# A graph-attention layer: the steps at which a side chain's pieces stand, and the engine that normalises the last quad

### What does this kernel compute?

```python
e = h_src @ attn_w[0, :IN_DIM] + h_dst @ attn_w[0, IN_DIM:] + attn_b[0]
e = jnp.where(e >= 0, e, NEG_SLOPE * e)
m = h_src @ proj_w[:, :IN_DIM].T + efeats @ proj_w[:, IN_DIM:].T
e_max = jax.ops.segment_max(e, dst, num_segments=n_nodes)
e_exp = jnp.exp(e - e_max[dst])
denom = jax.ops.segment_sum(e_exp, dst, num_segments=n_nodes)
alpha = e_exp / denom[dst]
z = jax.ops.segment_sum(alpha[:, None] * m, dst, num_segments=n_nodes)
out = jnp.concatenate([nfeats, z], axis=1) @ apply_w.T + apply_b
...
x = _layernorm(x + relu(out), axis=-1)
```

### What does the change do?

The pieces of the side chain stand at other steps, on DVE at a step's end rather than its beginning (n is q - NQ):

| piece | engine | step before | step after |
|---|---|---|---|
| destinations, `o_key` | DVE | 2, beginning | 0, end |
| transposes of features | PE | 4 | 0 |
| key row | PE | 3 | 1 |
| copies `o_vt`, `o_xt` | ACT | 4 | 1 |
| mask, wall, rows | DVE | 4, beginning | 2, end |
| products | PE | 5 | 2 |
| logits | DVE | 6, beginning | 3, end |
| logit row | PE | 6 | 4 |
| maximum | DVE | 7, beginning | 5, end |
| exponential | ACT | 7 | 5 |
| weighting | DVE | 8, beginning | 6, end |
| sum over edges | PE | 8 | 7 |
| residual and moments | DVE | 9, beginning | 8, end |
| scale (`o_ln`, `o_rstd`) | ACT | 9 | 9 |
| output `o_out` | DVE | 10, beginning | 11, end |

At step NQ + 10 ACT normalises quad NQ - 3 ahead of the scales (`ln_var`, `rstd`) of the last two quads; the last quad, NQ - 1, is normalised by DVE at the end of step NQ + 11.

```diff
         s_ln = sem("s_ln")
         s_shift = sem("s_shift")
         s_norm = sem("s_norm")
+        s_norm_last = sem("s_norm_last")
         s_store = [sem(f"s_store{i}") for i in range(3)]
 
 
...
                 m = q - 13
                 if is_quad(m):
                     slot = (j - 13) % 3
-                    sp.wait_ge(s_norm, m + 5)
+                    if isinstance(m, int) and m == NQ - 1:
+                        sp.wait_ge(s_norm_last, 1)
+                    else:
+                        sp.wait_ge(s_norm, m + 5)
                     if isinstance(m, int) and m == NQ - 1:
                         for w in range(NW - 4 * (NQ - 1)):
                             g = 4 * m + w
...
 
                         act.wait_ge(s_setup, 1)
                         nc.scalar.copy(src_now[:, j // 6, :], src_col[:, bass.ds((q + 7) * 4, 24)]).then_inc(s_src, 1)
-                if is_pair_step(q, j):
+                def scales():
+
                     t, at = i * 6 + (j - 12) // 2, (j - 12) % 4
                     act.wait_ge(s_var, t * 3 + 3)
                     nc.scalar.activation(ln_var[:, at:at + 2, :], var64[:, at:at + 2, :], ACT.Ln,
                                          bias=eps_col[0:PW, :], scale=1.0 / F).then_inc(s_ln, 1)
-                if is_pair_step(q, j):
                     act.wait_ge(s_ln, t * 2 + 1)
                     nc.scalar.activation(rstd[:, at:at + 2, :], ln_var[:, at:at + 2, :], ACT.Exp,
                                          scale=-0.5).then_inc(s_ln, 1)
-                if is_quad(m):
+
+                def normalise():
+
                     act.wait_ge(s_shift, i * 6 + (j - 13) // 2 + 1)
                     slot, n = slot_round(j, i, 13, 3)
                     act.wait_ge(s_store[slot], 16 * n)
...
                                                     bias=shift[:, (j - 13) % 4, b:b + 1],
                                                     scale=rstd[:, (j - 13) % 4, b:b + 1])
                     last.then_inc(s_norm, 1)
+
+                if isinstance(q, int) and q == NQ + 10:
+                    normalise()
+                    scales()
+                else:
+                    if is_pair_step(q, j):
+                        scales()
+                    if is_quad(m) and not (isinstance(q, int) and m == NQ - 1):
+                        normalise()
                 if is_batch_step(q, j, 3):
                     k = i * 3 + (j - 6) // 4
                     act.wait_ge(s_soft, k * 6 + 3)
                     ge(act, s_col, k)
                     nc.scalar.activation(weight[:], shifted[:], ACT.Exp).then_inc(s_exp, 1)
-                if isinstance(q, int) and q == NQ + 4:
+                if isinstance(q, int) and q == NQ + 1:
                     act.wait_ge(s_o_tr, 1)
                     nc.scalar.copy(o_vt[:].rearrange("p t e -> p (t e)"), o_vt_ps)
                     nc.scalar.copy(o_xt[:].rearrange("p t e -> p (t e)"), o_xt_ps).then_inc(s_o_cp, 1)
-                if isinstance(q, int) and q == NQ + 7:
+                if isinstance(q, int) and q == NQ + 5:
                     act.wait_ge(s_o_max, 1)
                     nc.scalar.activation(o_weight[:], o_drop[:], ACT.Exp).then_inc(s_o_exp, 1)
                 if isinstance(q, int) and q == NQ + 9:
...
                 if isinstance(q, int) and q == 2 * RING - 1:
                     for n in range(1, 6):
                         where(done, n)
-                if isinstance(q, int) and NQ + 2 <= q:
-                    crowded_edges(q - NQ)
-
                 def variance(n):
 
                     if not is_pair_step(q, j):
...
                 moments(6, 8)
                 split(3)
                 batch(5)
+                if isinstance(q, int) and q == NQ + 11:
+                    slot, n = slot_round(j + 1, i, 13, 3)
+                    dve.wait_ge(s_shift, NQ // 2)
+                    dve.wait_ge(s_store[slot], 16 * n)
+                    for b in range(8):
+                        last = nc.vector.tensor_scalar(out_sb[:, slot, b, :], r_sb[:, (NQ - 1) % 4, b, :],
+                                                       rstd[:, (NQ - 1) % 4, b:b + 1],
+                                                       shift[:, (NQ - 1) % 4, b:b + 1], ALU.mult, ALU.add)
+                    last.then_inc(s_norm_last, 1)
+                if isinstance(q, int) and NQ <= q:
+                    crowded_edges(q - NQ)
             quads(dve, step, NQ - 1 + 13)
 
 
```

More of the change, by code:

```diff
@@ L816, in step @@
                     last.then_inc(s_h, 1)
-                if isinstance(q, int) and q == NQ + 3:
+                if isinstance(q, int) and q == NQ + 1:
                     pe.wait_ge(s_parts, 4 * NQ)
@@ L822, in step @@
                     last.then_inc(s_o_key_row, 1)
-                if isinstance(q, int) and q == NQ + 4:
+                if isinstance(q, int) and q == NQ:
                     pe.wait_ge(s_cp, NQ)
@@ L832, in step @@
                     last.then_inc(s_o_tr, 1)
-                if isinstance(q, int) and q == NQ + 5:
+                if isinstance(q, int) and q == NQ + 2:
                     pe.wait_ge(s_o_cp, 1)
@@ L845, in step @@
                     last.then_inc(s_o_prod, 1)
-                if isinstance(q, int) and q == NQ + 6:
+                if isinstance(q, int) and q == NQ + 4:
                     pe.wait_ge(s_o_logit, 1)
@@ L850, in step @@
                     last.then_inc(s_o_logit_row, 1)
-                if isinstance(q, int) and q == NQ + 8:
+                if isinstance(q, int) and q == NQ + 7:
                     pe.wait_ge(s_ycp, NQ)
@@ L1083, in crowded_edges @@
             def crowded_edges(n):
-                if n == 2:
+                if n == 0:
                     dve.wait_ge(s_o_dst, 16 * OT)
@@ L1092, in crowded_edges @@
                                           ).then_inc(s_o_key, 1)
-                elif n == 4:
+                elif n == 2:
                     dve.wait_ge(s_o_key_row, 1)
@@ L1108, in crowded_edges @@
                     nc.vector.tensor_scalar(o_row_i[:], o_last[:], float(NO_NODE), None, ALU.add)
-                elif n == 6:
+                elif n == 3:
                     dve.wait_ge(s_o_prod, 1)
@@ L1116, in crowded_edges @@
                                           ).then_inc(s_o_logit, 1)
-                elif n == 7:
+                elif n == 5:
                     dve.wait_ge(s_o_logit_row, 1)
@@ L1122, in crowded_edges @@
                     nc.vector.tensor_tensor(o_drop[:], o_leaky[:], o_max[:], ALU.subtract).then_inc(s_o_max, 1)
-                elif n == 8:
+                elif n == 6:
                     dve.wait_ge(s_o_exp, 1)
@@ L1128, in crowded_edges @@
                     nc.vector.tensor_copy(o_yw[:, :, F], o_weight[:]).then_inc(s_o_yw, 1)
-                elif n == 9:
+                elif n == 8:
                     dve.wait_ge(s_o_z, 1)
@@ L1142, in crowded_edges @@
                     last.then_inc(s_o_var, 1)
-                elif n == 10:
+                elif n == 11:
                     dve.wait_ge(s_o_ln, 2)
```

### What does the profiler show before the change?

The page is one execution under the profiler, slowest core; times in us unless marked ns, Lnnn a source line. Parts: engine busy times, 40 slices in busy tenths (PEclk is TensorE's granted clock), DMA queues, the critical chain, the costliest instruction groups (busy, mean ns, idle before and its releaser), DMA issues.

```text
span 709.5 us, 20958 instructions
## 1 busy us (share of the span) xinstructions
PE 603.9 (85%) x5192; PEld 546.1 (77%) x5192; DVE 596.9 (84%) x3016; ACT 446.3 (63%) x1284; POOL 459.7 (65%) x481
## 2 busy tenths in 40 slices
PE   4136799997999999989989998999999999996730
PEld 2036688886999899989979998988899899994630
DVE  4445489999999899989989998998999899999750
ACT  0001225775678678767867876876877687876571
POOL 0677777777777777777777777777677777700001
PEclk9557899999999999999999999999999999998765
DMA  0445754655666566666666666666566566632120
GB/s 16 46 97 83 171 116 90 153 132 121 137 150 157 138 150 154 150 135 157 159 147 139 158 147 139 161 144 162 132 151 155 135 164 141 158 91 53 39 53 24
DMA packets 201318, 88.74 MB, mean 125 GB/s; under 512 B 80867, under 2 KB 193847, under 8 KB 201240
## 3 DMA queue, kind: packets, MB, share of 16 engines
q1 hardware_dynamic: 186200, 72.57, 41.8%
q0 software_dynamic: 15040, 15.40, 12.8%
HBM read 62.01 MB, written 25.92 MB: 124 GB/s over the span
## 4 chain that ended last, share of the span: by engine, by line
PE 46%; DVE 25%; issue 12%; ACT 7%; DMA 4%; SPq 3%; POOL 1%; DVEq 1%; ACTq 0%; POOLq 0%
PE bank L809 9%; PE bank L755 8%; PE bank L813 8%; PE bank L760 7%; ACT out_sb L681 5%; DVE stats L1237 5%; DVE hot L1204 4%; PE bank L794 4%; PE bank L798 4%; PE bank L806 3%; DVE y L1247 3%; DMA x_sb<-in_x 2%; DVE r_sb L1220 2%; SPq L497 2%; ACT xt_sb L662 1%
## 5 line engine op out<-in xcount | busy, mean ns | idle before, releaser
L587 POOL DMA_INDIRECT v_sb<-in_x,src_now x448 | 437.3, 976 | 141.0 <-issue 130.2
L681 ACT ACTIVATE out_sb<-r_sb,shift,rstd 112x64 f32<-112x64 f32 x896 | 308.1, 429 | 2.5 <-DVE shift L1196 2.5
L660 ACT COPY vt_sb<-bank 96x512 f32<-96x512 f32 x112 | 65.1, 581 | 207.2 <-PE bank L798 202.1
L813 PE MATMUL bank<-y,hot 128*112 128x128 f32 x896 | 177.5, 281 | 20.7 <-DVE hot L1204 20.6
L809 PE MATMUL bank<-node_w,xt_sb 128*112 128x128 f32 x896 | 185.6, 290 | 0.0
L813 PEld LDWEIGHTS bank<-y,hot 128*112 128x112 f32 x896 | 132.2, 182 | 24.0 <-DVE hot L1204 24.0
L809 PEld LDWEIGHTS bank<-node_w,xt_sb 128*112 128x112 f32 x896 | 130.4, 181 | 25.8 <-issue 25.8
L1237 DVE BATCH_NORM_STATS2 stats<-r_sb 112x6 f32<-112x64 f32 x896 | 145.5, 204 | 1.0
L1204 DVE TENSOR_SCALAR hot<-order,pair_col,alpha 128x112 f32<-128x112 f32 x448 | 121.8, 343 | 19.9 <-issue 19.1
L755 PE MATMUL bank<-edge_w,vt_sb 96*128 96x128 f32 x896 | 124.2, 283 | 16.6 <-ACT xt_sb L662 8.8
L755 PEld LDWEIGHTS bank<-edge_w,vt_sb 96*128 96x128 f32 x896 | 112.5, 197 | 21.0 <-ACT xt_sb L662 12.4
(11 more groups left out here) (236 smaller groups left out, 526.5 us busy)
## 6 DMA issues: line engine op xcount, KB each, us to landing
x_sb<-in_x SPq DMA_DIRECT2D x111, 224.0 KB
out<-out_sb SPq DMA_DIRECT2D x111, 224.0 KB
pair_b<-pair_scratch SPq DMA_DIRECT2D x112, 112.0 KB
v_sb<-in_x,src_now POOLq DMA_INDIRECT x448
v_sb<-in_edge_attr SPq DMA_DIRECT2D x448, 16.0 KB
first_row<-first_scratch SPq DMA_DIRECT2D x1, 240.0 KB, 4.2
margin_row<-margin_scratch SPq DMA_DIRECT2D x1, 240.0 KB, 6.4
dst_rows_i<-in_dst SPq DMA_DIRECT2D x1, 195.3 KB
```

The source lines that it names most:

```text
L587: pool.indirect_dma_start(out=v_sb[:, j % VRING, w, 0:F], out_offset=None, in_=x, in_offset=bass.IndirectOffsetOnAxis(ap=src_now[:, j // 6 ...
L681: last = nc.scalar.activation(out_sb[:, slot, b, :], r_sb[:, (j - 13) % 4, b, :], ACT.Identity, bias=shift[:, (j - 13) % 4, b:b + 1], scal ...
L813: last = nc.tensor.matmul(h[0:PW, at:at + 2 * F], hot[:, (j - 9) % 2, w, :], y2[:, (j - 9) % RING, w, :, 0:F], start=False, stop=(w == 3))
```

### How fast was the old version?

| | |
|---|---|
| median of 3 runs | 717.41 us |
| profiled execution's own time | 711.1 us |
| its span in the trace | 709.5 us |
| PE busy | 603.9 us (85%) |
| DVE busy | 596.9 us (84%) |
| ACT busy | 446.3 us (63%) |
| GpSimd busy | 459.7 us (65%) |
| last quad but one has `hot` made (DVE) | at 672.82 us |
| last normalising operation of ACT ends | at 695.26 us |
| second scatter issued by GpSimd | at 699.87 us |

### What did the forecast say?

VectorE (DVE) was taken to pace the last thirteen steps, stopping for side-chain answers. 5.9 - 1.1 + 2.7 - 0.4 = 7.1 us, rounded to 7, takes 717.4 to about 710.4 us, range 706.5 to 714.0.

### Did it help?

The kernel now needs 1.2% less time.

With the change the kernel takes 707.55 us (median of 4 runs, 705.82 to 711.32); the kernel before, run beside it, 717.94 us. The ratio is 0.988 (95% interval 0.9832 to 0.9928), that is 8.6 us (5.2 to 12.1) less; the two medians by themselves lie 10.4 us apart. Ratios compare fast runs only, and in the second turn of the experiments three of the 13 runs of the kernel before were slow.

The account below looks back on a forecast made before the run.

Parts of the forecast that it names:

- The two parts of the sum: In the last thirteen steps: 4.8 us gained from the moved side chain and 2.3 us from the new end.
- All four stops go, the DVE work itself stays.: On DVE in the last thirteen steps: stops of 2.12, 1.34, 0.90 and 1.50 us vanish, together 5.86 us; its work remains.
- 1.1 us come back as one more wait for ACT.: Near step 119: `r_sb` waits once more for ACT to free its buffer, giving back about 1.1 us.
- The counter-case of about 719 us: Six odd steps each wait 1.06 us more, DVE's last quad waits for quad 108's store: 8.5 us back; no separate chance.
- The end saves 2.7 us net on ACT.: Behind the scales: 5.4 us off ACT's stretch, less some 2.7 us because quad 109 delays the scales.
- The last stores lose 0.4 us, and the stores' and the scatter's tail stays as it was.: At the end: last stores queue behind quad 110's store, one issue of about 0.4 us; the tail behind is unchanged.

### Why was the prediction right, and where a step of it missed?

**The main cause.** The kernel became faster, by 8.6 us (5.2 to 12.1), because DVE no longer stops for the answers of the side chain. In the trace of the kernel before DVE stood still for 2.12 us ahead of `o_logit`, 1.34 ahead of the row's `o_wall`, 0.90 ahead of `o_rcp` and 1.50 ahead of `o_out`; after the change none of these stops is there, and the stretch from the `hot` of step 112 to the last `var` fell from 51.06 to 44.88 us. With the chain moved alone the kernel took 710.19 us, a ratio of 0.9897, and its tail (from that `hot` to the first scatter) was 57.06 us, against 56.92 with the whole change and 63.06 before. It is the step between question and answer that does it, and not the earlier place: with DVE's pieces where the change puts them, but three of TensorE's answers made in the step in which they are fetched, DVE stopped for 4.72 and 2.81 us (the longer one in part because TensorE ran at 0.50 of its clock there), the tail was 64.25 us, and the time was that of the kernel before (718.27 us, ratio 0.9996).

**The forecast of 710.4 us, range 706.5 to 714.0.** The time of 707.55 us lies within the range. The two parts of the sum, 4.8 us from the chain and 2.3 from the end, were not what the traces show: 6.18 and about 0. That their sum of 7 still came near the 6.14 us of the traces is luck, one error of 1.4 us against another of 2.3 the other way. Of the chances, the larger one (0.53) was on a change within 1% and 0.43 on over 1%; measured were 1.2%, with an interval of 0.7 to 1.7 that holds both.

**"All four stops go, the DVE work itself stays."** Right: 5.86 us of brackets are gone, and a fifth of 0.18 us ahead of `o_yw` (the weighted products) with them.

**"1.1 us come back as one more wait for ACT."** DVE can fill a buffer of `r_sb` only when ACT has normalised the quad that used it. The direction was right, the size too large. `r_sb` waited 0.16, 0.44 and 1.06 us for its buffer before, and 1.06, 0.75 and 0.64 us after: two new waits, but two old ones went, 0.79 us more in all. A piece was left out of the sum as well: the two operations of `o_out`, 0.53 us, moved behind the last `var` and so out of the stretch. 5.86 + 0.18 + 0.53 - 0.79 = 5.78 us of the 6.18 are read from rows; the remaining 0.4 us lie in small gaps. The counter-case of about 719 us, six such waits of 1.06 us and DVE held up by the store of quad 108, did not come: there are three waits, 2.45 us together, and the row of DVE's normalising has no wait ahead of it.

**"The end saves 2.7 us net on ACT."** Nearly right: from the last `var` to ACT's last operation it went from 8.72 to 6.58 us, 2.14 less. Quad 109 stands ahead of the scales of the last two quads and holds them up by 2.9 us (2.7 were expected).

**"The last stores lose 0.4 us, and the stores' and the scatter's tail stays as it was."** The first half was about right, the second failed. From ACT's last operation to the first scatter the kernel before took 3.28 us and the changed one 5.46, which ate all that ACT had saved. The queue is the smaller part of it: with quad 110's store left out the gap was still 4.98 us, 0.48 less. The larger part is the tail that was to stay: from the last issue to the landing of the last stores it went from 1.51 to 3.15 us.

Two packets that load instructions fall among the last stores after the change, and none did before. The last one of queue q14 starts 2.1 to 2.8 us behind DVE's last operation in all eight traces, and the change makes DVE work to the end. Before, that operation ended at 687.81 us, 7.5 us ahead of ACT's, and the last packets started between 688.2 and 689.9 us, well ahead of the last stores (issued from 695.28 us); after, it ended at 693.10 us, 0.15 us ahead of ACT's, and they started at 695.4 (q8) and 695.7 us (q14). That such a packet costs this was tried by itself: with the chain moved, the old end, and DVE merely kept busy until the last stores, the q14 packet fell among them, and the gap grew from 3.28 to 4.21 us. The q8 packet does not follow DVE's end: in that run it had gone 5.1 us ahead of it, and with the new end put into the kernel before 2.7 us ahead. Why it came late in the changed kernel stays open, and its share, some 0.7 us, is only read from rows (DMA pieces of 2.36 and 2.44 us with one packet, 3.12 to 3.15 with two). Which engine asked for each packet, and on which DMA engine it held up the store, the views don't tell; that the store's last part then trickles in (at 4 to 12 GB/s with quad 110's store left out) is read from the DMA view.

That a few late packets keep GpSimd waiting fits the Trainium skill, "DMA: Bandwidth & Descriptors", section "Why a DMA increments its semaphore by 16 and not by 1": a DMA runs on up to 16 engines that finish independently, and only the full count means that all has landed. The traces agree in so far as GpSimd's wait ends with the landing of the last store. By the section "Queues, rings and completion order" of that page of the Trainium skill, each DMA engine takes turns between queues, a whole packet at a time. The traces agree in so far as the DMA piece was 1.51 us without an instruction packet, 2.36 and 2.44 with one and 3.12 to 3.15 with two; that these packets ran on the stores' own DMA engines they do not show.

**The new end by itself.** It is worth something only while DVE stops: put into the kernel before alone it shortened the tail by 2.31 us (713.25 us, ratio 0.9935), and beside the moved chain by 0.14 us.

**What stays open.** The ratios of the runs give 1.4 to 2.5 us more than the tails of the traces, in each of the five comparisons (8.6 and 8.2 against 6.1 and 6.2 for the whole change, for example); the medians give 0.2 to 4.2 us more. Each interval holds the smaller figure. The part ahead of step 112 ended anywhere between 635.48 and 645.40 us, the earliest in the only profile of the kernel before, whose execution took 711.1 us where its median is above 717. Whether that part also became faster by some 2 us can't be told from these runs.

### What carries over to other kernels?

When an engine that sets the pace runs a side chain in between its main work, put a step between each question and the fetching of its answer: here three answers fetched in the step in which they were made brought 7.5 us of stops and took the whole gain away. Before you move work from a busy engine to an idle one at the very end, look at what else the idle engine's early end was good for; and count the idle time that such a move uses once only, as the stops that gave it may go by the same change. Compare the stretch that a change touches, not the spans: those of the two profiles were 709.5 and 709.7 us here.

### What did the runs show of the hardware?

Packets that load instructions run beside a kernel's own DMAs until its end: the three last stores (136 KB) took 1.51 us behind their last issue with no such packet among them, 2.44 with one and 3.12 with two. The last one of queue q14 started 2.1 to 2.8 us behind VectorE's last operation in all eight traces.

TensorE's products for the listed edges took 2.4 us in the kernel before (663.3 to 665.7 us, granted clock 1.00), and 4.0 us (662.86 to 666.87 us) where the granted clock was 0.50, that is 1.2 GHz instead of 2.4, in the kernel whose answers are made in the step in which they are fetched. The stretch at 0.50 began at about 659.5 us, and in the 6.5 us ahead of it TensorE had been busy for 1.71 us.
